# GpSimd's work placed around the split of the maxima, and the start of LayerNorm and of the projections reordered, in an attention and mixture-of-experts layer

**Trace summary.** How to read it: one execution, slowest core, us unless ns; L and a number is a source line. 1 busy time by engine, 2 the same in 40 slices (tenths; PEclk the granted TensorE clock), 3 DMA queues, 4 the chain that set the end, 5 groups by cost and what they waited for, 6 DMA issues and landing times.

```text
span 1133.3 us, 31528 instructions
## 1 busy us (share of the span) xinstructions
PE 1079.1 (95%) x12962; PEld 588.3 (52%) x12962; DVE 808.6 (71%) x1514; ACT 711.8 (63%) x943; POOL 552.5 (49%) x688
## 2 busy tenths in 40 slices
PE   3898999999999999999999999999999999999987
PEld 2534334444344444898898988544444344444432
DVE  7897999999999998222222222699999999999910
ACT  2634667667767767444444444677776776777686
POOL 2325587787878860000000000367786777874623
PEclk9999999999999999999999999999999999999999
DMA  5776544627456286778878777346637456274110
GB/s 172 248 259 203 175 131 140 205 83 210 146 169 204 78 259 200 225 225 233 236 226 235 236 229 223 93 114 174 189 84 227 130 169 199 75 210 114 35 38 20
DMA packets 134645, 193.21 MB, mean 170 GB/s; under 512 B 13718, under 2 KB 107766, under 8 KB 134454
## 3 DMA queue, kind: packets, MB, share of 16 engines
q1 hardware_dynamic: 125126, 170.99, 50.3%
q0 software_dynamic: 9376, 20.20, 5.9%
HBM read 118.69 MB, written 72.35 MB: 169 GB/s over the span
## 4 chain that ended last, share of the span: by engine, by line
PE 83%; DVE 12%; ACT 2%; DMA 2%; issue 1%; SPq 1%; ACTq 0%
PE psV L994 17%; PE psS L950 17%; PE psM L950 14%; PE psS L1069 11%; PE psX L950 6%; PE psS L1082 6%; DVE mx L1241 5%; PE psS L1058 5%; DVE xn L1233 2%; PE psX L1026 2%; PE psS L1050 1%; ACT probs L919 1%; DVE stats L1214 1%; PE psV L1111 1%; PE psX L1031 1%
## 5 line engine op out<-in xcount | busy, mean ns | idle before, releaser
L919 ACT ACTIVATE probs<-psS 128x1024 f32<-128x1024 f32 x512 | 501.0, 1022 | 178.4 <-PE psS L950 170.9
L1241 DVE TENSOR_REDUCE mx<-psM 128x1 f32<-128x512 f32 x772 | 504.2, 684 | 43.8 <-PE psM L950 35.4
L950 PE MATMUL psS<-qstack,kstack 75*32 75x512 bf16 x4096 | 315.9, 380 | 3.1 <-ACT probs L919 1.8
L950 PE MATMUL psM<-kstack,qstack 72*32 72x512 bf16 x3088 | 289.2, 382 | 8.2 <-DVE mx L1241 5.1
L707 POOL DMA_INDIRECT w_e<-slot_outs,slots x128 | 122.2, 954 | 338.0 <-ACT probs L919 306.9
L994 PE MATMUL psV<-probs,v_s 128*32 128x512 f32 x2048 | 268.7, 595 | 0.6 <-ACT probs L919 0.6
L950 PEld LDWEIGHTS psM<-kstack,qstack 72*32 72x32 bf16 x3088 | 84.5, 94 | 207.2 <-DVE mx L1241 152.6
L1241 DVE TENSOR_REDUCE mx<-psX 128x1 f32<-128x512 f32 x252 | 171.7, 681 | 5.7 <-PE psX L950 3.7
L950 PEld LDWEIGHTS psS<-qstack,kstack 75*32 75x32 bf16 x4096 | 110.4, 96 | 99.7 <-ACT probs L919 14.7
L1069 PE MATMUL psS<-h,w_e 128*128 128x256 f32 x576 | 148.0, 380 | 0.6 <-ACT h L851 0.6
L1303 DVE TENSOR_TENSOR ys<-psS,w_e 128x256 f32<-128x256 f32 x72 | 30.6, 425 | 159.5 <-PE psS L1082 159.5
(11 more groups left out here) (184 smaller groups left out, 806.3 us busy)
## 6 DMA issues: line engine op xcount, KB each, us to landing
w_e<-in_wall SPq DMA_DIRECT2D x72, 578.0 KB, 4.0
stack_rows<-parts SPq DMA_DIRECT2D x90, 384.0 KB
qstack<-stack_rows SPq DMA_DIRECT2D x64, 288.0 KB
kstack<-stack_rows SPq DMA_DIRECT2D x64, 288.0 KB
xs<-slot_rows SPq DMA_DIRECT2D x72, 128.0 KB, 3.9
slot_outs<-ys SPq DMA_DIRECT2D x72, 128.0 KB, 4.0
qk_f<-qk_rows SPq DMA_DIRECT2D x13, 512.0 KB
xn<-in_x SPq DMA_DIRECT2D x8, 512.0 KB, 5.7
```

The lines of the kernel that those rows point to most:

```text
L919: act.activation(probs[:, u % CH, 2 * half:2 * half + 2, :], psS[:, 2 * half:2 * half + 2, :], ACT.Exp, scale=SCALE).then_inc(s_exp, 1)
L950: mm = pe.matmul(dst[32 * n:32 * (n + 1), :], lhsT[:, 32 * n:32 * (n + 1)], rhs, start=True, stop=True, tile_position=(0, 32 * n))
L1241: dve.reduce_max(mx[:, i % CH, col:col + 1], max_banks[max_bank(g, i)], AX.X).then_inc(s_mx, 1)
```

**Old kernel.**

| | PE | DVE | ACT | POOL |
|---|---|---|---|---|
| busy, us | 1079.1 | 808.6 | 711.8 | 552.5 |
| share of the span | 95% | 71% | 63% | 49% |

**Reference program.**

```
xn  = layernorm(x)                                   # over the 128 numbers, no weights
q, k, v = split(xn @ Wqkv.T + bqkv)                  # per batch and head: 512 x 8
p   = softmax(q @ k.T / 8**0.5)                      # 512 x 512 per head
att = (p @ v, heads side by side) @ Wo.T + bo
g   = softmax(xn @ gate_w + gate_b);  top 2 of 8 per token
h   = gelu(gelu(xn @ w1[e] + b1[e]) @ w2[e] + b2[e]) # 128 -> 256 -> 256
ffn = sum over the two experts of g[e] * (h @ w3[e] + b3[e])
out = x + att + ffn
```

**Modification.** LayerNorm's four groups of four batches become five, of 1, 3, 4, 4 and 4 batches; the first batch has its own load, ahead of the constants, and TensorE and ScalarE wait for six constants instead of fourteen. A group's statistics no longer run before the normalisation of the group before it. ScalarE's table for the square root is loaded by a first call on a dummy, and from the third group on ScalarE normalises one tile in four. TensorE turns a batch when that batch is normalised, not its group. Projections 5 and 6 stand ahead of turns 8 to 11, and one batch of projections less is left behind the first maxima.

GpSimd waits in unit 12 for the split of the maxima. Its split of q and k moves from unit 6 to unit 3 (batch 0: unit 15), the placing of spares and expert tiles to unit 0, its combines to units 1 or 13, and the scatters get fixed units. In batch 6 its tensor work is spread over the units instead of following them; SyncE issues the first expert loads in the fourth quarter of batch 6, behind all scatters, instead of at its start.

```diff
...
-        LN_GROUPS = 4
+        LN_BATCHES = (0, 1, 4, 8, 12, NB)
+        LN_GROUPS = len(LN_BATCHES) - 1
+        def group_tiles(i):
+            return CH * LN_BATCHES[i], CH * LN_BATCHES[i + 1]
...
-        CONSTANTS = 16 * 14
+        s_first = sem("s_first")
+        FIRST_CONSTANTS, CONSTANTS = 16 * 6, 16 * 8
...
-        AHEAD_OF_MAX = [("turn", 0), ("q", 0), ("k", 0), ("turn", 1), ("v", 0), ("deviation", 1), ("q", 1), ("k", 1),
-                        ("turn", 2), ("v", 1), ("q", 2), ("k", 2), ("turn", 3), ("v", 2), ("gates", 0),
-                        ("deviation", 2)] + project(3) + [("logits", 0)] + \
-            quads_of("turn", 4, 8) + [("gates", 1), ("deviation", 3)] + project(4) + [("logits", 1)] + \
-            quads_of("turn", 8, 12) + project(5)
+        AHEAD_OF_MAX = [("turn", 0), ("q", 0), ("k", 0), ("deviation", 1), ("v", 0), ("turn", 1), ("q", 1), ("k", 1),
+                        ("turn", 2), ("v", 1), ("deviation", 2), ("q", 2), ("k", 2), ("normalise", 2), ("turn", 3),
+                        ("v", 2), ("gates", 0)] + project(3) + [("logits", 0)] + \
+            quads_of("turn", 4, 8) + [("deviation", 3), ("gates", 1)] + project(4) + \
+            [("normalise", 3), ("logits", 1)] + project(5) + [("deviation", 4)] + project(6) + [("normalise", 4)] + \
+            quads_of("turn", 8, 12)
         BESIDE_MAX = quads_of("turn", 12, 16) + quads_of("gates", 2, 4) + quads_of("logits", 2, 4)
         EARLY = len(BESIDE_MAX)
-        BESIDE_MAX = BESIDE_MAX + sum([project(g) for g in range(6, 13)], [])
-        BEHIND_MAX = sum([project(g) for g in range(13, NB)], [])
+        BESIDE_MAX = BESIDE_MAX + sum([project(g) for g in range(7, 14)], [])
+        BEHIND_MAX = sum([project(g) for g in range(14, NB)], [])
...
+        def spread(b, first, n):
+            return [UNITS * b + first + i * (UNITS - first) // n for i in range(n)]
+        SCATTERED = [11] * 4 + spread(1, 8, 9) + spread(2, 6, 10) + sum([spread(b, 5, 12) for b in range(3, 6)], []) + \
+            [UNITS * 6 + u for u in (0, 0, 1, 1, 6)]
+        SPARED = sum([[UNITS * b + i // 2 for i in range(3)] for b in range(3, 6)], []) + \
+            [UNITS * 6 + 6 + i // 2 for i in range(SPARE - 9)]
+        assert len(SCATTERED) == TILES and len(SPARED) == SPARE
...
         def scatter_unit(t):
-            return 8 + 79 * t // TILES
+            return SCATTERED[t]
         def spare_unit(k):
-            return 87 + k // 2
+            return SPARED[k]
...
         def combine_unit(g):
             at = max(gather_unit(g) + 7, UNITS * (g + 1) + 6)
-            return at if at % UNITS < MAX_END - 2 else at - at % UNITS + UNITS
+            if at >= UNITS * (NB - 2):
+                return at
+            return at + (1 - at % UNITS if at % UNITS <= 1 else 13 - at % UNITS if at % UNITS <= 13 else UNITS + 1 - at % UNITS)
...
-            for dst, src in ((xn[:, 0:2 * CH, :].rearrange("p (b c) d -> p b (c d)", c=CH), x_v[0:2]),
-                             (xn[:, 2 * CH:4 * CH, :].rearrange("p (b c) d -> p b (c d)", c=CH), x_v[2:4])):
-                sp.dma_start(dst, src.rearrange("b p k -> p b k")).then_inc(s_x[0], 16)
-            for dst, src in ((ident_s[:, :], ident), (wq_s[:, :], wq), (wk_s[:, :], wk), (wv_s[:, :], wv),
-                             (wo_s[:, :], wo), (bq_s[:, :], bq), (bk_s[:, :], bk),
-                             (bv_s[:, :], bv.partition_broadcast(P)), (bo_s[:, :], bo.partition_broadcast(P)),
+            def load_x(first, last, group):
+                sp.dma_start(xn[:, CH * first:CH * last, :].rearrange("p (b c) d -> p b (c d)", c=CH),
+                             x_v[first:last].rearrange("b p k -> p b k")).then_inc(s_x[group], 16)
+            load_x(0, 1, 0)
+            for dst, src in ((ident_s[:, :], ident), (wq_s[:, :], wq), (bq_s[:, :], bq), (wk_s[:, :], wk),
+                             (bk_s[:, :], bk), (wv_s[:, :], wv)):
+                sp.dma_start(dst, src).then_inc(s_first, 16)
+            load_x(1, 2, 1)
+            load_x(2, 4, 1)
+            for dst, src in ((wo_s[:, :], wo), (bv_s[:, :], bv.partition_broadcast(P)), (bo_s[:, :], bo.partition_broadcast(P)),
                              (gw_s[:, 0:NE], gate_w), (gb_s[:, :], gate_b.partition_broadcast(P)),
                              (prio_s[:, :], prio.partition_broadcast(P)), (iota_s[:, :], iota.partition_broadcast(P)),
                              (tri_f, tri)):
                 sp.dma_start(dst, src).then_inc(s_const, 16)
             for b in range(4, NB, 2):
-                sp.dma_start(xn[:, CH * b:CH * (b + 2), :].rearrange("p (b c) d -> p b (c d)", c=CH),
-                             x_v[b:b + 2].rearrange("b p k -> p b k")).then_inc(s_x[b // 4], 16)
+                load_x(b, b + 2, b // 4 + 1)
...
-                if moe:
-                    scattered_all(sp)
-                    sp.wait_ge(s_etile, 1)
-                    sp.wait_ge(s_y, AHEAD + PER * (b - MOE0))
-                    settle(sp)
-                    for t in range(WBUFS):
-                        n = PER * (b - MOE0) + t
-                        if t < XBUFS:
-                            load_rows(n, t)
-                        load_weights(expert_of(n), t)
...
+                    if moe and q == 3:
+                        scattered_all(sp)
+                        sp.wait_ge(s_etile, 1)
+                        sp.wait_ge(s_y, AHEAD + PER * (b - MOE0))
+                        settle(sp)
+                        for t in range(WBUFS):
+                            n = PER * (b - MOE0) + t
+                            if t < XBUFS:
+                                load_rows(n, t)
+                            load_weights(expert_of(n), t)
...
             pool.wait_ge(s_ones, 1)
             place_v(0)
-            pool.wait_ge(s_xn, LN_GROUPS)
+            pool.wait_ge(s_xn, NB)
+            pool.wait_ge(s_xa, NB - LN_BATCHES[2])
             split(1, first_f[1], first_parts[1])
...
-                for u in range(UNITS if not moe else 0):
+                for u in range(UNITS):
                     now = UNITS * b + u
+                    if u == MAX_END and has_next(b):
+                        pool.wait_ge(s_mp, 4 * (b + 2))
                     for t in range(TILES):
                         if scatter_unit(t) == now:
                             paced(now)
                         place_v(b + 1)
                         if b == 0:
                             place_slots()
-                    if u == 6 and has_qk(b):
+                    if u == (UNITS - 1 if b == 0 else 3) and has_qk(b):
                         split(b + 3)
                     if u == UNITS // 2:
                         add_bias(b)
-                    if (b, u) == (1, 10):
+                    if (b, u) == (1, 0):
                         place_spares()
-                    if (b, u) == (2, 10):
+                    if (b, u) == (2, 0):
                         place_tiles()
-                if moe:
-                    place_v(b + 1)
-                    split(b + 3)
-                    add_bias(b)
...
+            def normalise(i):
+                t0, t1 = group_tiles(i)
+                act.wait_ge(s_shift, i - 1)
+                for t in range(t0 + CH - 1, t1, CH):
+                    act.activation(xn[:, t, :], xn[:, t, :], ACT.Identity, bias=small[:, 6, t:t + 1],
+                                   scale=small[:, 4, t:t + 1]).then_inc(s_xa, 1)
...
+            act.wait_ge(s_gpad, 2)
+            act.activation(warm[:, :], gw_s[:, NE:NE + 1], ACT.Sqrt)
             deviation(0)
+            act.wait_ge(s_first, FIRST_CONSTANTS)
...
-            pe.wait_ge(s_const, CONSTANTS)
+            pe.wait_ge(s_first, FIRST_CONSTANTS)
             pe.wait_ge(s_gpad, 2)
             pe.wait_ge(s_xn, 1)
             def run_up(kind, g):
+                if kind in ("deviation", "normalise"):
+                    return
                 if kind == "turn":
-                    if g % 4 == 0:
-                        pe.wait_ge(s_xn, g // 4 + 1)
+                    pe.wait_ge(s_xn, g + 1)
+                    if g >= LN_BATCHES[2]:
+                        pe.wait_ge(s_xa, g + 1 - LN_BATCHES[2])
                     if g >= 2:
                         pe.wait_ge(s_gx, g - 1)
                     turn_rows(psS[:, g % 2, :], xn[:, CH * g:CH * (g + 1), :], s_gxt)
...
-                max_tiles(1, BEHIND_TILES * n // 7, BEHIND_TILES * (n + 1) // 7)
+                max_tiles(1, BEHIND_TILES * n // 4, BEHIND_TILES * (n + 1) // 4)
...
             def normalise(i):
-                t0, t1 = TILES // LN_GROUPS * i, TILES // LN_GROUPS * (i + 1)
+                t0, t1 = group_tiles(i)
                 dve.wait_ge(s_sd, i + 1)
                 link(dve.reciprocal(small[:, 4, t0:t1], small[:, 3, t0:t1]))
+                if i >= 2:
+                    dve.scalar_tensor_tensor(out=small[:, 6, t0:t1], in0=small[:, 0, t0:t1], scalar=-1.0,
```

(47 more changed lines are left out.)

**Effect.** New time over old: 1.0238, so slower.

The changed kernel takes 1155.55 us (median of four runs, 1154.82 to 1157.84), the kernel before 1128.05 us beside it: a ratio of 1.0238, 95% interval 1.0218 to 1.0257.

A forecast was written before the change was run, and what follows sets the result against it. It took TensorE and VectorE as both nearly full in the attention batches. From 1127.6 us it took 6 us for the splits and 6.5 us for the start, giving 1115 us, between 1107 and 1124.

The forecast's parts named there:

- the sum of the run-up: Second gain, at the kernel's start: first maxima about 3.5 us earlier, batch 0 about 6.5 us earlier.
- an earlier start of TensorE: Run-up: with a first group of one batch, TensorE starts some 8 us earlier; VectorE gains only about 3 us.
- the projection less behind the maxima: Between first maxima and batch 0: one projection, about 3.2 us, moved ahead, helping batch 0 start about 6.5 us earlier.
- The gain from the splits: First gain, splits of the maxima in attention batches: of 12.6 us TensorE waits, about 8 can go; 6 us taken.
- the way to the other side: Expert stage opens some 10 us later through late scatters and loads, half the gains arrive: about 1132 us; slower 0.06.

**Why the prediction was wrong.**

It forecast 1115 us; the kernel took 1155.55 us instead of 1128.05 us.

**The main cause is the new run-up.** The change has two parts: the reordered LayerNorm and projections, and the placing of GpSimd's work with the expert loads. With the second part alone, and the run-up as before, the kernel took 1137.28 us, 1.0054 of the kernel before; with everything it is 1.0238. The largest single piece of the run-up's price is one wait: projection 6 (q, k and v of batch 6), now ahead of the first maxima, goes into the buffer in which projection 3 waits for its store. That store is issued at 45.84 us, behind the stores and eight reads of batch 0's stack rows (its parts of q and k), and lands 10.27 us later; ScalarE waits 8.8 us for it, TensorE 10.3 us, and TensorE then works at half clock (0.50) from 60 to 70 us. With the two stores of projection 3 moved ahead of those eight reads, and nothing else, the first reduction of maxima began at 53.2 instead of 62.6 us and the kernel took 1145.31 us.

**Step that failed: the sum of the run-up.** The prediction took projection 6 as 3.2 us of TensorE's time and let the maxima start 3.5 us earlier. It counted engine time and left out that projections share three buffers, each free only when a store of 512 KB has landed. Before, this was hidden: the store went out at 47.38 us, landed 8.5 us later, and the buffer was wanted at 58.55 us. The maxima came 13.9 us later (62.03 against 48.16 us).

**Also in that step: an earlier start of TensorE is not an earlier end.** TensorE did start at 7.22 us instead of 16.71 us. But it then waited 1.9 us for VectorE's normalised tiles and 4.5 us for an eviction of v, which stood behind a square root for which ScalarE had waited 3.1 us and behind ScalarE's new normalisations. It was granted only 0.83 to 0.95 of the clock in each 10 us from 10 to 40 us, where it had 1.00 before: three of its seven pairs of matmuls for q ahead of the maxima took 2.07 or 2.08 us and the others 1.02 to 1.12 us, where before only the first took so long. VectorE in turn waited 5.1 us for one square root, since a group's statistics no longer run while ScalarE is busy. Even with the stores moved, the first reduction started 4.6 us later than before (53.2 against 48.6 us). That these waits make up the remainder is read from the trace; no run takes them away one by one.

**Also in that step: the projection less behind the maxima.** It was to bring some 3 us. The stretch from the run-up's store of the maxima to batch 0's became 1.3 us shorter (50.1 against 51.4 us), but not by the projection: with the GpSimd part alone, which leaves the projection there, it was 49.4 us, and with projection 6 put back beside the maxima and the rest of the change kept, 49.4 us too. Three other traces with projection 6 ahead of the maxima have 52.9, 52.9 and 53.0 us; in them batch 0 waits 4.8 to 4.9 us for the stored parts of batch 2's q and k, against 0.8 us before.

**The gain from the splits was half right.** Late in the kernel it came as described: the split's last operation takes 226 ns at the median and 227 at most, and the batches between the stores of the maxima in batches 7 and 14 take 321.8 instead of 326.1 us, 4.4 us less. The prediction left 0.3 us of waiting to every undisturbed split; TensorE waited for none of these seven. In the early batches, where the larger part was expected, TensorE's wait for the same eight splits from 100 to 480 us is 9.7 us, against 8.6 us before. GpSimd's split of q and k left unit 12 in most batches, but its list, full of scatters one every 1.26 us, ran late, and the bias addition listed for unit 8 came to stand in unit 12: its 1.27 us at 309.02 us hold the last operation of the split, which takes 1.93 instead of 0.22 us (the 0.56 us of it ahead of the addition's recorded start are open). In batches 3 to 6 these clashes make 5.8 of the 9.7 us; no run moves the addition alone. The prediction had named GpSimd's list as nearly full and still did not ask what the full list pushes where. The Trainium skill (SBUF — State Buffer, Who interferes with whom) says that a VectorE instruction with two SBUF inputs contends with a GpSimd instruction that reads SBUF; the trace agrees, as the 1.93 us against 0.22 us show, and the same operation beside a scatter of 0.98 us alone took 0.23 us (405.00 us).

**The expert stage was taken as a small risk and happened in full.** The prediction named late scatters and expert loads as the way to the other side, at some 10 us. From the store of the maxima in batch 6 to that in batch 7 the kernel takes 326.5 instead of 316.1 us. It is not the order of the loads: with the loads ahead of the six stores of q and k parts it was still 327.0 us, as the pause moved to the next row loads. With the weights, which need no scatter, back at the start of batch 6 and the row loads ahead of the stores, it was 318.4 us, and with that and the old run-up the kernel took 1132.45 us, a ratio of 1.0011. So the weights are most of it; 2.3 us are left for the late rows and scatters. The DMA engines were used for 0.12 of the time from 450 to 455 us and nearly full (0.96 and 0.93) from 465 to 475 us: the change took weight loads of 578 KB that had gone out 32 us ahead of their first matmul and put them 4.6 us ahead of it, into a stretch without room. The Trainium skill (DMA: Bandwidth & Descriptors, Issuing engines are not separate DMA queues) says that transfers of all issuing engines run on the same 16 DMA engines and interleave; the trace bears on it only in that the stores, rows and weights, all issued by SyncE, together fill them at 301 and 310 GB/s.

**What to carry to other kernels.**

Before work is moved ahead, list what it waits for besides engines: the buffer it writes and the transfer that frees it, and where that transfer stands in its issuer's list. An in-order queue that is full pushes its later entries: ask which operation now falls where the moved one was. Loads that need nothing late should not be tied to loads that do.

**What the runs showed of the hardware.**

A store of 512 KB issued behind eight reads of 288 KB took 10.3 us to land, where the same kind of store took 6.0 us later in the run-up (72.92 us). In TensorE's pause of 10.3 us the granted clock fell to 0.50 (from 56 us), and it stayed there to 72 us although TensorE was busy for 9.90 of the 10 us from 60 to 70 us; a pause in 465 to 470 us was likewise followed by 0.50 in the next 5 us. A VectorE operation with two inputs in SBUF took 1.93 us beside a GpSimd addition of 1.27 us, and 0.23 us beside GpSimd's issue of a scatter (0.98 us). One kernel had four runs from 1144.56 us at a mean granted clock of 0.986 to 1159.05 us at 0.973; why its runs differ so is not shown.
